# Position products in four groups of 32 rows, with later gate weights and another order at the end

**Profile.** How to read it: one execution, slowest core, us unless ns; L and a number is a source line. 1 busy time by engine, 2 the same in 40 slices (tenths; PEclk the granted TensorE clock), 3 DMA queues, 4 the chain that set the end, 5 groups by cost and what they waited for, 6 DMA issues and landing times.

```text
span 246.4 us, 6675 instructions; the slowest of 8 cores (243.1 to 246.4 us)
## 1 busy us (share of the span) xinstructions
PE 226.5 (92%) x2675; PEld 188.9 (77%) x2675; DVE 175.7 (71%) x491; ACT 144.2 (59%) x312; POOL 59.2 (24%) x114
## 2 busy tenths in 40 slices
PE   0697899999899999899999999999999989999891
PEld 0485678877778778688898778786877979997791
DVE  2559788859777758977618984988597576687743
ACT  2578788777697978668727768555554032433200
POOL 3251592222040320221302350403022023000232
PEclk9999999999999999999999999999999999999798
DMA  4899101000000000000000000000000000000011
GB/s 122 154 305 264 61 1 45 3 0 4 3 0 4 4 0 3 3 0 3 3 0 3 4 0 4 0 5 0 3 0 4 3 0 0 3 0 3 1 43 43
DMA packets 5230, 6.76 MB, mean 27 GB/s; under 512 B 880, under 2 KB 3312, under 8 KB 5200
## 3 DMA queue, kind: packets, MB, share of 16 engines
q1 hardware_dynamic: 4992, 6.32, 9.7%
q10 hardware_dynamic: 208, 0.02, 0.1%
HBM read 5.82 MB, written 0.52 MB: 26 GB/s over the span
## 4 chain that ended last, share of the span: by engine, by line
PE 68%; DVE 17%; ACT 6%; issue 4%; POOL 2%; DMA 1%; POOLq 0%; DVEq 0%; ACTq 0%
PE ps_work L992 14%; PE ps_scores L961 13%; PE ps_work L935 6%; PE ps_work L942 5%; PE ps_work L937 5%; PE ps_work L936 5%; PE ps_work L1133 3%; PE ps_scores L969 3%; PE ps_work L1073 3%; PE ps_work L1198 2%; PE ps_work L1000 2%; PE ps_scores L1142 2%; DMA xin<-in_x 1%; ACT probs L699 1%; ACT sq L761 1%
## 5 line engine op out<-in xcount | busy, mean ns | idle before, releaser
L587 POOL TENSOR_SCALAR_AFFINE_SELECT probs<-probs 128x384 f32<-128x384 f32 x64 | 31.3, 521 | 103.3 <-ACT probs L699 103.3
L699 ACT ACTIVATE probs<-ps_scores 128x384 f32<-128x384 f32 (+1 forms) x96 | 43.5, 533 | 17.5 <-PE ps_scores L969 17.5
L992 PE MATMUL ps_work<-v,probs 128*64 128x66 f32 x1280 | 40.9, 223 | 0.4 <-DVE th L1586 0.4
L992 PEld LDWEIGHTS ps_work<-v,probs 128*64 128x64 f32 x1280 | 38.7, 138 | 3.2 <-issue 2.5
L1408 DVE TENSOR_REDUCE ssq<-sq 128x8 f32<-128x512 f32 x32 | 21.4, 681 | 11.4 <-ACT sq L761 11.0
L961 PE MATMUL ps_scores<-q_lo,k_hi 64*128 64x256 f32 (+2 forms) x128 | 28.4, 440 | 0.1
L1421 DVE TENSOR_TENSOR qk<-qk,rms 128x512 f32<-128x512 f32 x32 | 23.4, 770 | 0.1
L935 PE MATMUL ps_work<-w_lo,xT_hi 128*128 128x512 f32 x48 | 21.8, 454 | 1.1 <-ACT xT_hi L794 0.9
L761 ACT ACTIVATE sq<-ps_work 128x512 f32<-128x512 f32 x32 | 19.7, 614 | 4.7 <-PE ps_work L937 3.0
L961 PE MATMUL ps_scores<-q_hi,k_lo 64*128 64x256 f32 (+2 forms) x128 | 20.8, 320 | 0.0
L961 PE MATMUL ps_scores<-q_hi,k_hi 64*128 64x256 f32 (+2 forms) x128 | 20.8, 320 | 0.0
(11 more groups left out here) (212 smaller groups left out, 468.4 us busy)
## 6 DMA issues: line engine op xcount, KB each, us to landing
hT<-in_gate_up_T SPq DMA_DIRECT2D x3, 256.0 KB, 7.5
dn<-in_down_T SPq DMA_DIRECT2D x1, 576.0 KB, 8.3
xin<-in_x SPq DMA_DIRECT2D x2, 256.0 KB, 3.6
hT<-in_Wk SPq DMA_DIRECT2D x2, 256.0 KB, 6.4
hT<-in_Wq SPq DMA_DIRECT2D x2, 256.0 KB, 7.0
hT<-in_Wv SPq DMA_DIRECT2D x2, 256.0 KB, 7.5
probs<-in_WkT SPq DMA_DIRECT2D x1, 512.0 KB, 7.3
wp<-in_Wproj SPq DMA_DIRECT2D x1, 512.0 KB, 8.7
```

The lines of the kernel that those rows point to most:

```text
L587: last = pool.affine_select(out=v, in_=v, compare_op=ALU.is_ge, fill=0.0, base=0, pattern=[[0, len(cols)], [1, P]], channel_multiplier=-1)
L699: act.activation(pr[2 * (m % 2) + b][:, c0:c0 + n], ps_s[(3 * m + k) % 2][b][:, skipped:skipped + n], ACT.Exp).then_inc(exp_ready, 1)
L992: last = pe.matmul(y[rows_, i * P:i * P + VW], pr[h % 4][:, at:at + P // 2], vg[g][:, j, c:c + VW], start=(j == 0), stop=(j == i))
```

**Timings so far.**

| what | value |
|---|---|
| median of three runs | 247.74 us (247.69 to 248.82) |
| the profiled execution | 248.14 us, span 246.4 us (core 4) |
| spans of the eight cores | 243.1 to 246.4 us |
| TensorE busy | 226.5 us (92%) |
| VectorE busy | 175.7 us (71%) |
| ScalarE busy | 144.2 us (59%) |
| GpSimd busy | 59.2 us (24%) |
| chain that ended last | PE 68%, DVE 17%, ACT 6% |
| granted TensorE clock, 231 to 235 us | cores 0 to 7: 0.62, 0.68, 0.71, 1.00, 0.57, 0.78, 1.00, 0.59 |

**Reference program.**

```python
# x: (16, 512, 128); 16 heads of 64
q, k = rmsnorm(x @ Wq), rmsnorm(x @ Wk); v = x @ Wv
gate = softplus(einsum('bthd,hd->bht', k, u_n) / sqrt(64))
bias = -(i - j) * softplus(omega)[h] * slope[h] * gate[b, h, j]     # causal: j <= i
y = softmax(q @ k.T / sqrt(64) + bias) @ v
x = x + layernorm(attention(layernorm(x)) @ Wproj)
x = x + layernorm(moe(layernorm(x)))                                 # routed + shared expert
```

**Patch.** The position columns of a turn are turned twice, into rows 0 to 63 and 64 to 127, and each copy has 32 rows for either head. The position products of the first two units use one copy each and stand together behind the split products of both units; those of the third unit use the first copy and stand behind both of its tiles' products. In the prologue the two halves of the gate-weight products stand behind chunks 5 and 6 instead of 3 and 4, VectorE's work for them moves accordingly, and the position rows are loaded ahead of two weight chunks. In the tail the last gate product of VectorE stands ahead of the earlier sequence's output statistics. An output part's mean is subtracted before its root is awaited, and one multiply-add then makes the output.

```diff
@@ -203,7 +203,7 @@
         q_tok = qk[:, 0:NT * HD].rearrange("p (n h d) -> p n h d", h=H, d=D)
         k_tok = qk[:, NT * HD:2 * NT * HD].rearrange("p (n h d) -> p n h d", h=H, d=D)
         vg = [sb(f"v{g}", [P, NT, HG * VW]) for g in range(2)]
-        al = sb("alibi_tok", [P, NT, P], BF16)
+        al = sb("alibi_tok", [P, NT, 2 * AL * PAIRS // 2], BF16)
         al_rest = sb("alibi_rest", [P, 2, NT, HG])
         alT = [sb(f"alibi_keys{g}", [P, T], BF16) for g in range(2)]
         alQ = sb("alibi_queries", [P, PAIRS // 2, T], BF16)
@@ -423,6 +423,7 @@
         late_weighed = sem("late_weighed")
         late_down = sem("late_down")
         late_ready = sem("late_ready")
+        late_less_mean = sem("late_less_mean")
 
         def late_nth(name):
 
@@ -514,7 +515,8 @@
             for k, g in W_CHUNKS[3:]:
                 src = {"q": Wq, "k": Wk, "v": Wv}[k]
                 sp.dma_start(w_raw[:, w_cols(k, g)], src[:, g * BANK:(g + 1) * BANK]).then_inc(w_loaded[k, g], 16)
-            sp.dma_start(rows_f[:, :], alibi_rows_in.partition_broadcast(P)).then_inc(rows_in, 16)
+                if (k, g) == ("k", 1):
+                    sp.dma_start(rows_f[:, :], alibi_rows_in.partition_broadcast(P)).then_inc(rows_in, 16)
             for dst, c in zip(gu_raw, GU_PIECES):
                 sp.dma_start(dst, gate_up_T[:, c]).then_inc(gu_in, 16)
             sp.dma_start(tri_f, tri_in.rearrange("p (e k) -> p e k", k=E)).then_inc(experts_in, 16)
@@ -943,12 +945,9 @@
                                         tok[:, n, 2 * m:2 * m + 2, :].rearrange("p h d -> p (h d)"), ident[:, :])
                 return last
 
-            def scores(t, m, k):
+            def products(t, m, k):
 
                 n_unit = 3 * m + k
-                if k == 0:
-                    pe.wait_ge(q_lo_ready, nth(t, 0, PAIRS, m))
-                    pe.wait_ge(k_lo_ready, nth(t, 0, PAIRS, m))
                 if n_unit >= 2 or t > 0:
                     pe.wait_ge(exp_ready, nth(t, 0, N_S, 2 * (n_unit - 2) + 1))
                 qh, ql, kh, kl = q_hi[m % 2], q_lo[m % 2], k_hi[m % 2], k_lo[m % 2]
@@ -959,18 +958,39 @@
                     for lhs, rhs in ((kh, ql), (kl, qh), (kh, qh)):
                         for b in range(2):
                             pe.matmul(ps_s[n_unit % 2][b][:, c:c + n], lhs[half_of(b), keys], rhs[half_of(b), queries],
-                                      start=lhs is kh and rhs is ql, stop=False)
-                    last = []
-                    if k == 0 and m % 4 == 0:
-                        pe.wait_ge(alT_ready, nth(t, 0, 2, m // 4))
-                    if k == 0 and t == 0 and m < PAIRS // 2:
-                        pe.wait_ge(al_rows_ready, m + 1)
+                                      start=c == 0 and lhs is kh and rhs is ql, stop=False)
+                    c += n
+
+            def positions(t, m, k, copy, j, b):
+
+                group = AL * PAIRS // 2
+                rows_ = slice((2 * copy + b) * group, (2 * copy + b + 1) * group)
+                end = sum(max(WIDTH[i], MIN_COLS) for i in UNITS[k][:UNITS[k].index(j) + 1])
+                return pe.matmul(ps_s[(3 * m + k) % 2][b][:, end - WIDTH[j]:end], alT[m // 4][rows_, j * P:(j + 1) * P],
+                                 alQ[rows_, m % 4, T - WIDTH[j]:T], start=False, stop=j == UNITS[k][-1])
+
+            def first_units(t, m):
+
+                pe.wait_ge(q_lo_ready, nth(t, 0, PAIRS, m))
+                pe.wait_ge(k_lo_ready, nth(t, 0, PAIRS, m))
+                products(t, m, 0)
+                products(t, m, 1)
+                if m % 4 == 0:
+                    pe.wait_ge(alT_ready, nth(t, 0, 2, m // 4))
+                if t == 0 and m < PAIRS // 2:
+                    pe.wait_ge(al_rows_ready, m + 1)
+                for k in range(2):
                     for b in range(2):
-                        last.append(pe.matmul(ps_s[n_unit % 2][b][:, c + n - WIDTH[j]:c + n], alT[m // 4][half_of(b), keys],
-                                              alQ[half_of(b), m % 4, T - WIDTH[j]:T], start=False, stop=True))
-                    c += n
-                for b in range(2):
-                    last[b].then_inc(scores_ready, 1)
+                        positions(t, m, k, k, UNITS[k][0], b).then_inc(scores_ready, 1)
+
+            def third_unit(t, m):
+
+                products(t, m, 2)
+                for j in UNITS[2]:
+                    for b in range(2):
+                        last = positions(t, m, 2, 0, j, b)
+                        if j == UNITS[2][-1]:
+                            last.then_inc(scores_ready, 1)
 
             def pv(t, off, h):
 
@@ -1028,7 +1048,8 @@
                         pe.wait_ge(ident_ready, 1)
                         pe.wait_ge(pads_ready, 1)
                     for n in range(NT):
-                        last = pe.transpose(w.bitcast(BF16)[:, n * P:(n + 1) * P], al[:, n, :], ident_b[:, :])
+                        last = pe.transpose(w.bitcast(BF16)[0:P // 2, n * P:(n + 1) * P], al[:, n, :], ident_b[:, :])
+                        last = pe.transpose(w.bitcast(BF16)[P // 2:P, n * P:(n + 1) * P], al[:, n, :], ident_b[:, :])
                     last.then_inc(al_turned, 1)
                 elif kind == "xT":
                     if t >= 0:
@@ -1106,19 +1127,18 @@
                     piece(-1, kind, i)
                     if (kind, i) == ("xT", 0):
                         turn_u()
-                    if (kind, i) in (("qk0", 3), ("qk0", 4)):
-                        gate_weights(i - 3)
+                    if (kind, i) in (("qk0", 5), ("qk0", 6)):
+                        gate_weights(i - 5)
 
             def iteration(t):
 
                 for m in range(PAIRS):
-                    scores(t, m, 0)
-                    scores(t, m, 1)
+                    first_units(t, m)
                     for kind, h in pvs(t, m):
                         piece(t, kind, h)
                     for kind, i in ahead_of_third_unit(t, m):
                         piece(t, kind, i)
-                    scores(t, m, 2)
+                    third_unit(t, m)
                     for kind, i in behind_third_unit(t, m):
                         piece(t, kind, i)
 
@@ -1447,7 +1467,7 @@
 
                 def column(k, r):
 
-                    heads = al[:, :, :].rearrange("p n (b z) -> p n b z", b=2)[:, :, :, 0:AL * PAIRS // 2]
+                    heads = al[:, :, :].rearrange("p n (b z) -> p n b z", b=2)
                     return heads.rearrange("p n b (m r) -> p n m b r", r=AL)[:, :, :, :, 3 * k + r]
 
                 def pairs(a):
@@ -1647,9 +1667,11 @@
                     if (kind, i) == ("qk0", 1):
                         omega_slopes()
                     if (kind, i) == ("qk0", 4):
+                        root_fixed(-1, 1, 0, 0)
+                    if (kind, i) == ("qk0", 5):
+                        scale_pair(-1, 1, 0, 0)
+                    if (kind, i) == ("qk0", 6):
                         gate_weights()
-                        root_fixed(-1, 1, 0, 0)
-                        scale_pair(-1, 1, 0, 0)
                     if (kind, i) == ("tk", 0):
                         root_fixed(-1, 1, 0, 1)
                         scale_pair(-1, 1, 0, 1)
@@ -1790,16 +1812,23 @@
                 dve.wait_ge(late_down, k + 1)
                 late_statistics(f"lno_{k}", late_down_tiles(k))
 
-            def late_output_norm(k):
-
-                late_apply(f"lno_{k}", [attn_last[:, n, :] for n in OUT_PARTS[k]], late_down_tiles(k))
+            def late_centred(k):
+
+                dve.wait_ge(late_aggr, late_tiles(f"lno_{k}"))
+                for i, n in enumerate(OUT_PARTS[k]):
+                    last = dve.tensor_scalar(attn_last[:, n, :], late_down_tiles(k)[i], late_mv[f"lno_{k}"][:, i, 0:1], None,
+                                             ALU.subtract)
+                last.then_inc(late_less_mean, 1)
 
             def late_output(k):
 
-                rows_ = slice(OUT_PARTS[k].start, OUT_PARTS[k].stop)
-                dve.wait_ge(late_out, late_nth(f"lno_{k}"))
-                dve.tensor_tensor(out_last[:, rows_, :], attn_last[:, rows_, :], x1_last[:, rows_, :],
-                                  ALU.add).then_inc(late_ready, 1)
+                dve.wait_ge(late_rstd, late_nth(f"lno_{k}"))
+                dve.wait_ge(late_less_mean, k + 1)
+                for i, n in enumerate(OUT_PARTS[k]):
+                    last = dve.scalar_tensor_tensor(out=out_last[:, n, :], in0=attn_last[:, n, :],
+                                                    scalar=late_rs[f"lno_{k}"][:, i:i + 1], in1=x1_last[:, n, :],
+                                                    op0=ALU.mult, op1=ALU.add)
+                last.then_inc(late_ready, 1)
 
             def tail():
 
@@ -1830,20 +1859,15 @@
                     late_times_up(1, i)
                 for i in range(NB - 1):
                     late_weigh(0, i)
+                for i in range(LATE_WEIGH, NB):
```

(19 more changed lines are left out.)

**Predicted.** TensorE was taken as the bound through the sixteen head pairs. Positions 2.5, transposes -0.3, start 0.7, end 1.0 + 0.7 made 4.6 us; less 0.6 for waits, a gain of 4.0 gave 243.7 us, range 242.0 to 245.9.

**Effect.** Run time went down by 1.2%.

The changed kernel takes 0.9879 of the time before (95% interval 0.9844 to 0.9914): 245.02 and 245.05 us in its two undisturbed runs, against 247.69 to 248.82 us; two more of its runs were disturbed on one die and are left out. The profiled execution took 245.05 us, its slowest core spans 243.3 us. 243.7 us had been forecast, within 242.0 to 245.9.

A forecast was written before the change was run, and what follows sets the result against it.

The forecast's parts named there:

- Positions: Head pairs: four 32-row position products side by side hide the second couple, 0.18 us a pair less 0.02, 2.5 us saved.
- Transposes of the columns: Turns of the position columns: four additional bf16 transposes per turn cost perhaps 0.3 us in all.
- Start: Prologue: moving both gate-weight products behind later key and query chunks gives the roots about 0.7 us.
- End: Tail: TensorE's idle 1.01 us before the last gate product goes, 1.0 us; shorter output parts save 0.7 us.
- Clock: Granted clock near 233 us, low on six of eight cores: may move the time either way by 1.5 us.
- Waits that open elsewhere: Whole kernel: 0.6 us taken off the gain, since ScalarE and VectorE are three quarters busy.
- the way to a slower kernel: Head pairs: first unit's exponentials also wait for second unit's products, 0.53 us a pair, 8.5 us, 252.2 us; slower: 0.04.

**Why the prediction came out in its range, and which steps of it missed.**

The main cause of the gain is the end of the kernel. With the two changes of the tail alone, the kernel took 0.9879 of its former time, as the whole change does. The end, from the tail's first broadcast of expert weights on, went from 19.77 us in the mean of the cores to 16.89, 2.88 us, more than the 2.59 by which the mean span fell. It did so in three parts: VectorE's last gate product no longer stands behind the earlier sequence's statistics, so TensorE's idle 1.0 us is gone (0.75 us of time); TensorE's clock no longer falls to half behind it on six of eight cores (1.6 us on each); and the chain that makes the output is shorter (0.98 us). Of the forecast gain of 4.0 us about 3.0 came (1 - 0.9879 of 247.7), and in part by other terms than those of the sum.

- **Positions, 2.5 us forecast, 0.45 measured. This step failed.** It held that a second couple of position products (a couple is one product for either head) would hide behind the first for 0.18 us a pair, less 0.02 for weight loads, and put nothing down for the passage from products of 64 rows to products of 32. The times here are from the first pair's scores to the sixteenth's, 15 pairs, 152.64 us before and 152.19 after. Side by side the products do run: with the first two units' position products on the same two groups of 32 rows, and all else as in the change, the 15 pairs took 153.86 us, 0.11 more a pair. It is 0.16 in the ten pairs in which TensorE waits for nothing, as forecast, and next to nothing in the other five. But TensorE loses 0.09 us ahead of each group of 32-row products, and a pair has two such groups. With the same products in the same order on two 64-row groups the 15 pairs took 152.09 us, 0.12 a pair under the run with two groups of 32. Saved 0.11, paid 0.12: the packing as a whole gives nothing. On the way back 0.15 us are lost only into 64-row score products, which do not follow these groups in the changed kernel; a run in which they do, with one more passage in and back in each pair, was 0.27 us a pair slower. The 0.45 us that did come are from the order: with couples of 64 rows in the new place the 15 pairs are 0.55 shorter than before, by a third unit that is 0.07 us shorter a pair. The Trainium skill, TensorEngine Tiling (Array Packing), "Key Properties", says "Mode switching requires drain: Changing tiling mode (not just tile) drains the TensorE". The trace agrees as far as the entry goes: the products start 0.27 us behind the score products ahead of them, and 0.18 us where they have 64 rows like these.
- **Transposes of the columns, 0.3 us forecast in all.** They cost 0.2 us: from its start to the next product a turn takes 0.34 us in place of 0.31 where TensorE waits ahead of it, and 0.34 in place of 0.21 the last time, where it doesn't.
- **Start, 0.7 us faster forecast, 0.54 slower measured. This step failed.** The roots of the squares do come sooner: the first logarithm on ScalarE stands 12.90 us behind the first statistics in the mean of the cores, and stood 14.00 before. But the first turn of keys comes later, 17.15 us behind them in place of 16.63. The gate logits stand in TensorE's fixed order ahead of the turn of the first keys, and they need VectorE's copy of the gate weights, which now comes behind its seventh sum of squares. On the slowest core TensorE stood idle 0.94 us there, and the clock fell to half on six of eight cores. The prediction looked at what the products stood ahead of, and not at who waits for their own result. With the gate weights back in their old place the start took 22.50 us in place of 23.55, and the clock kept its full value there on all eight. The kernel before had happened to start slowly: over four kernels with either place the roots come 0.6 us sooner with the later one, and the start takes 1.0 us longer.
- **End, 1.0 us for TensorE's idle time and 0.7 for the output chain forecast; 0.75 and 0.98 measured.** The sum held, 1.73 for 1.7, by luck in part: the one is a quarter of a microsecond too much and the other as much too little. With only the order of VectorE's work in the tail changed the end took 17.84 us, where the cores that had kept the full clock had taken 18.6, and the shorter output chain took that to 16.86. Where the last part was normalised in 0.42 and added in 0.29, one multiply-add of 0.35 is left.
- **Clock, left out of the sum as 1.5 us either way.** It came on the good side: about 1.6 us on six of eight cores (20.2 against 18.6 us for the end before), since the same 1.0 us of idle time, once taken away, left all eight at 2.4 GHz, in the whole change and in the two kernels with only the tail changed. The size was right; that it was tied to the very gap that the change removes was not seen, though the profile had both at the same place. The fall is no accident of one execution: in twenty others of the kernel before, 107 of 160 cores have a mean clock of 0.986 to 0.991 over their span and the rest 0.994 or more, while with the order in the tail changed alone all 32 cores of four executions have 0.993 or more. Two cores with the same gap had kept their clock, so the gap makes the fall possible and not certain.
- **Waits that open elsewhere, 0.6 us taken off; and the way to a slower kernel, 8.5 us from later exponentials.** Neither came in the pairs: the first is 0.15 us longer, with 0.1 us more of idle time, and its third unit waits 0.15 us for an exponential; the twelfth is 0.18 longer, with 0.04 of idle time, mostly by the turn of the columns. ScalarE waits longer for the positions (21.1 us in all against 17.5) and passes nothing on, because a product with v of 2.5 us stands between a first unit and the third that reuses its bank. One did open in the tail. Behind the sooner products, the first part's mean and variance are ready at 235.73 us, but GpSimd is still adding the earlier sequence's output until 236.14. Timeline of the kernel after, core 7:

```profile
234.87 1.27 POOL L642 TENSOR_TENSOR normed<-normed,x 128x512 f32<-128x512 f32 x1 [1.63 <-ACT normed L873]
...
235.48 0.25 DVE L1747 BATCH_NORM_AGGREGATE probs<-probs 128x2 f32<-128x6 f32 x2
...
236.22 0.19 POOL L627 TENSOR_SCALAR probs<-probs 128x2 f32<-128x2 f32 x1
```

The root of the first part starts 0.49 us behind its statistics, where it was 0.09 before. That this costs the whole 0.4 us was read from the trace and not tried.

The time fell within the range by luck, because errors of opposite sign met. In the mean of the cores the sum had 1.8 us too much for the positions with their transposes (2.2 for 0.45) and 1.2 for the start, against 1.2 too little for the clock and 0.6 for waits that did not come. That leaves 1.2 of the 1.4 us between the forecast 4.0 and the 2.59 of the mean span; the other 0.2 is the load, 4.26 us for 4.07, which the change does not touch.

**What to carry to other kernels.**

Before products are packed onto smaller row groups, count the passages between group heights in an iteration and price each from a trace: here a packing that saved 0.11 us a pair in the mean was undone by two passages of 0.09 each. Count also in how many iterations the engine never waits, since a saving is sure to be kept only there: here in ten of fifteen. When work is moved behind something critical, follow its own result as well: an engine in fixed order may meet its reader before it is there. And an idle microsecond of TensorE next to a granted clock under 1.00 should be priced as one term: removing it gave back 0.75 us of idle time, and 1.6 of clock on six of eight cores.

**What the hardware showed.**

- Changing the height of the row groups costs TensorE time here: 0.09 us from float32 products of 64 rows to bf16 products of 32, whether two or four follow and whether they are 128 or 512 columns wide, and 0.15 back to float32 score products of 64 rows. Into the product with v, which has 128 rows, it costs nothing (2.48 us in every kernel). Between products of 64 rows of the two types this gap is not there.
- What follows four bf16 products starts 0.16 us sooner when they stand on four groups of 32 rows than on two (0.32 against 0.48 us from their start), so they do run side by side; over 15 pairs 0.11 us a pair are left of it.
- TensorE's clock fell to half behind an idle time of 1.01 us near 230 us, on six of eight cores, and near 20 us, again on six, behind 0.64 to 0.94 us; two cores kept it through 1.01 us, one through 1.13, and near 24 us, in the kernels with the earlier gate weights, 31 of 32 through 1.64. So the length of the idle time alone does not tell whether the clock falls. With the gap near 230 us gone no core lost it there, in the whole change and in the six other kernels that have the new order.
